# Expert blocks laid out in two steps, and the last routing cut into pieces between the blocks' chunks

## The diff under test

Blocks are laid out in two steps. `EARLY` = 17 blocks are pairs of 128 rows that the first three batches alone fill; they are laid out, and their rows and records loaded, without the last batch. The other 15 pairs and 8 singles are laid out from what is left. In the second stage the last half batch's attention output, routing and the second layout are cut into pieces (`TAIL`) that stand ahead of single chunks of the first nine blocks, on all engines, with PSUM bank 7 to themselves. The first routing is written out batch by batch, with GpSimd's scatters in six parts between the next batch's steps. Counts are made by one scan instead of eight additions; the first layernorm's scale and shift are folded into two passes. Buffers are placed anew, so that the records overlay no operand of the last attention turn. At the attention's start, three query parts go out as each is made, the first row maxima wait for twelve operand loads alone, and less is blanked ahead of the first chores.

```diff
-    PAIRS = ((TOPK * TOKENS - E) // P + 1) // 2
+    EARLY = -((E * (BLOCK - 1) - TOPK * N * (B - 1)) // BLOCK)
+    PAIRS = EARLY + ((TOPK * TOKENS - E) // P + E - BH * EARLY - E + 1) // 2
     BLOCKS = PAIRS + E
-    PAIRED, SINGLE = slice(0, PAIRS), slice(PAIRS, BLOCKS)
+    SECTIONS = [slice(0, EARLY), slice(EARLY, PAIRS), slice(PAIRS, BLOCKS)]
...
+                if b == B - 1:
+                    plan_parts((at + 211, at + 215, at + 219), "lay", 0, 0)
...
+        TAIL = [[] for _ in range(HC * EARLY)]
...
+        last_half, last_job = (NTEAM - 1, 1), JOBS[-1]
+        plan_tail([0], "route", JOBS[-2], ROUTE_STEPS - 1)
+        for step, slot in enumerate((0, 2, 4)):
+            plan_tail([slot], "finish", last_half, step)
+        for step, slot in enumerate((6, 8, 10)):
+            plan_tail([slot], "rows", (B - 1, 1), step)
+        for step, slot in ((0, 10), (1, 12), (2, 14), (3, 15), (5, 17), (6, 19), (7, 20), (8, 21), (9, 23), (10, 24), (11, 25)):
+            plan_tail([slot], "route", last_job, step)
+        plan_tail([26, 28, 30, 32], "route", last_job, ROUTE_STEPS - 1)
+        plan_tail([27, 29, 31], "lay", 1, 0)
+
+        def tail(k, i, c):
+            return TAIL[HC * i + c] if k and i < EARLY else []
...
+        def first_routing():
...
+            for b in range(1, B):
+                yield from steps(b, (2,))
+                yield from folds((3 * b - 2,))
+                yield from scatters(b - 1, 0)
+                yield from steps(b, (3, 4))
+                yield from scatters(b - 1, 1)
...
+                if b == B - 2:
+                    yield "lay", 0, 0, WHOLE
+                yield from scatters(b - 1, 5)
+            yield from steps(B - 1, (SCATTER,))
...
         def sync_experts(k):
...
+            early, late = [[j for j in JOBS if j[0] == k and (j[1] < B - 1) == e] for e in (True, False)]
+            Q.wait_ge(laid_out, 3 * k + 1)
+            if k == 0:
+                Q.wait_ge(fold_act, 1 + E)
+                Q.wait_ge(fold_dve, 4)
+                for job in early[1:]:
+                    sync_rows_written(job)
+            else:
+                Q.wait_ge(*att_bank.full(("score", (NTEAM - 1) * TURN - 1)))
...
+            for i in range(SLOTS):
+                sync_load_record(k, i)
+            for job in early:
+                sync_rows_written(job)
+            for i in range(SLOTS):
+                sync_load_rows(k, i)
+            for i in range(SLOTS, EARLY):
+                sync_next_block(k, i)
+
+            Q.wait_ge(laid_out, 3 * k + 2)
             for e in range(E):
                 at = Q.value_load(end_i[0:1, e:e + 1], min_val=0, max_val=E * REGION)
                 Q.dma_start(rows_dram[k][bass.ds(at, P), :], filler_dram[0:P, :]).then_inc(filler_out[k], 16)
+            Q.wait_ge(laid_out, 3 * k + 3)
+            for job in late:
+                sync_rows_written(job)
             Q.wait_ge(filler_out[k], 16 * (E + 1))
+            for i in range(EARLY, BLOCKS):
+                sync_next_block(k, i)
...
             for i in range(BLOCKS):
+                vector_tail(k, i, 0)
                 vector_clip(k, i, 0)
...
+                vector_tail(k, i, 1)
                 vector_clip(k, i, 1)
...
-            if n % (2 * HALF_UNITS) == 0:
-                TE.wait_ge(lefts_in[s], 16 * LEFT_LOADS * (i // OPERANDS + 1))
-                TE.wait_ge(rights_in[s], 16 * RIGHT_LOADS * (i // OPERANDS + 1))
+            if n == 0:
+                TE.wait_ge(first_pair_in, 16 * (FIRST_LEFTS + len(FIRST_RIGHTS)))
+            elif n == (HALF_UNITS // PAIR if i == 0 else i * 2 * HALF_UNITS):
+                TE.wait_ge(lefts_in[s], lefts_before(i))
+                TE.wait_ge(rights_in[s], rights_before(i))
...
-            pool_blank(0)
+            pool_blank_values(0)
+            pool_blank_left(0)
             for chore in PREPARED:
                 pool_chore(*chore)
+            pool_blank_right(0)
```

More of the change, by code:

```diff
@@ L240, in build_macaron @@
         first = ExitStack()
-        sets.extend(RouteSet(k, first) for k in range(1, B))
+        sets.extend(RouteSet(k, first) for k in range(1, B - 1))
+        beyond = sbuf("beyond_the_blocks", [P, 4096], owner=first)
+        sets.append(RouteSet(B - 1, first))
         VEC = 2 * E + 2 * E * HC + E
@@ L483, in build_macaron @@
         PLACINGS = 2 * NTEAM
-        chores = [[] for _ in range(NSCORES + 2 * TURN)]
+        chores = [[] for _ in range(NSCORES)]
         def plan(slot, what, which, step, part=WHOLE):
@@ L534, in build_macaron, with plan_tail @@
                 plan_parts(range(at + 207, at + 239, 2), "route", job, 12)
[L535 to L539, removed]
+                if b == B - 1:
+                    plan_parts((at + 211, at + 215, at + 219), "lay", 0, 0)
+        at = (NTEAM - 1) * TURN + BT * UNIT + 19
+        for k in range(ROUTE_STEPS - 1):
+            if k != 4:
+                plan(at + (0, 2, 4, 5, 5, 6, 7, 8, 9, 10, 11, 12)[k], "route", JOBS[-2], k)
+        TAIL = [[] for _ in range(HC * EARLY)]
+        def plan_tail(slots, what, which, step):
+            for k, slot in enumerate(slots):
+                TAIL[slot].append((what, which, step, (k, len(slots))))
+        last_half, last_job = (NTEAM - 1, 1), JOBS[-1]
[10 more added lines that the diff above has]
+            return TAIL[HC * i + c] if k and i < EARLY else []
         def fillings(what, which):
@@ L584, in build_macaron @@
                     plan_banks(*chore)
[L585 to L590, removed]
+        for slot in range(0, NSCORES, 2):
+            att_bank.plan(("score", slot))
+            att_bank.plan(("score", slot + 1))
+            for n in max_units(slot + 1):
+                att_bank.plan(("max", n), 2)
@@ L591, in build_macaron @@
             for chore in chores[slot] + chores[slot + 1]:
                 plan_banks(*chore)
[L594 to L606, removed]
+        for slot in TAIL:
+            for what, which, step, part in slot:
+                for at, name in fillings(what, which):
+                    if at == step and part[0] == 0:
+                        tail_bank.plan(name)
@@ new lines, in build_macaron, with steps, scatters, folds @@
+        SCATTER = ROUTE_STEPS - 1
+        def first_routing():
+            def steps(b, which):
+                if b < B:
+                    for k in which:
+                        yield "route", JOBS[b], k, WHOLE
+            def scatters(b, part):
+                yield "route", JOBS[b], SCATTER, (part, 6)
+            def folds(pieces):
+                for n in pieces:
+                    if n <= E:
+                        yield "fold", n, 0, WHOLE
+            yield from steps(0, range(6))
+            yield from steps(1, (0,))
+            yield from steps(0, (6,))
+            yield from steps(1, (1,))
+            yield from steps(0, range(7, SCATTER))
+            yield from folds((0,))
+            for b in range(1, B):
[4 more added lines that the diff above has]
+                yield from scatters(b - 1, 1)
+                yield from steps(b, (5,))
+                yield from folds((3 * b - 1, 3 * b))
+                yield from steps(b + 1, (0,))
+                yield from steps(b, (6,))
+                yield from scatters(b - 1, 2)
+                yield from steps(b + 1, (1,))
+                yield from steps(b, (7,))
+                yield from scatters(b - 1, 3)
+                yield from steps(b, (8, 9))
+                if b == B - 1:
+                    yield "folded", 0, 0, WHOLE
+                yield from scatters(b - 1, 4)
+                yield from steps(b, (10, 11))
+                if b == B - 2:
+                    yield "lay", 0, 0, WHOLE
+                yield from scatters(b - 1, 5)
+            yield from steps(B - 1, (SCATTER,))
@@ L716, in sync_attention @@
                 tiles = slice(half * HT, (half + 1) * HT)
-                for k in range(TOPK):
-                    Q.dma_start(mixed[k][:, tiles, :], results(0, 0)[:, tiles, k, :]).then_inc(mixed_first[half], 16)
+                Q.dma_start(first_mixed[:, tiles, :, :], results(0, 0)[:, tiles, :, :]).then_inc(mixed_first[half], 16)
             Q.dma_start(o_t[:, 0, 0:P], w_qkv).then_inc(w_att_in, 16)
@@ L858, in pool_program @@
             for n in range(2):
-                G.iota(blocks_i[:, n, PAIRED], pattern=[[1 + n, PAIRS]], base=0, channel_multiplier=0)
-                G.iota(blocks_i[:, n, SINGLE], pattern=[[1, E]], base=0, channel_multiplier=0)
+                for some, tiles in zip(SECTIONS, (BH, BH, 1)):
+                    G.iota(blocks_i[:, n, some], pattern=[[tiles if n else 1, some.stop - some.start]], base=0,
+                           channel_multiplier=0)
             G.iota(spares_i[:, :], pattern=[[1, BH]], base=RESULTS, channel_multiplier=BH)
@@ L865, in pool_program @@
             G.tensor_copy(filler[:, :, GOES].bitcast(I32), spares_i[:, :]).then_inc(pool_made, 1)
[L866 to L872, removed]
```

(129 more changed lines are left out.)

358 lines of the change are left out of this document (188 added, 170 removed).

## The program it belongs to

```python
def ffn(x):                       # 8 experts, top 2, hidden 512
    xf = layernorm(x) * ln_g + ln_b
    scores, idx = top_k(xf @ router_w, 2)
    gates = scatter(softmax(scores), idx)          # (tokens, 8)
    for e in range(8):
        h = layernorm(xf) * eg[e] + eb[e]
        x1 = h @ W1[e] + b1[e]
        x2 = clip(h @ W2[e] + b2[e], -20, 20)
        hid = clip(x1 * (x2 * sigmoid(x2)), -1e4, 1e4)
        out += gates[:, e] * clip(hid @ Wo[e] + bo[e], -1e4, 1e4)
    return out

def attention(x):                 # 16 heads of 8
    q = (x @ W_qkv.T) by heads
    return (softmax(q @ q.T / sqrt(8)) @ q) @ W_o.T

x = x + 0.5 * ffn(layernorm(x))
x = x + attention(layernorm(x))
x = x + 0.5 * ffn(layernorm(x))
```

## The kernel as it stood

| what | before |
|---|---|
| time, median of 3 runs | 1504.23 us (1501.38 to 1505.74) |
| profiled execution: its time, its span | 1502.27 us, 1500.5 us |
| TensorE (matmul) busy | 1251.2 us, 83% |
| DVE busy | 1172.9 us, 78% |
| ScalarE busy | 895.3 us, 60% |
| GpSimd busy | 506.9 us, 34% |
| TensorE's granted clock over the span | 0.945 |

### Its profile

One profiled execution on the slowest core, in us unless ns is written; L12 is line 12 of the kernel. 1 busy time (PEld: TensorE's weight loads), 2 busy tenths in 40 slices (PEclk: granted clock), 3 DMA queues, 4 the chain that ended last, 5 costly groups with the idle time before them and its releaser, 6 DMA issues.

```text
span 1500.5 us, 29407 instructions
## 1 busy us (share of the span) xinstructions
PE 1251.2 (83%) x10053; PEld 654.2 (44%) x10053; DVE 1172.9 (78%) x2286; ACT 895.3 (60%) x1874; POOL 506.9 (34%) x593
## 2 busy tenths in 40 slices
PE   2911999994269999999999999999999834999992
PEld 1911888884112222322322323223232213888882
DVE  6780888886398899889898888988989262888885
ACT  1300555553027888878778887788877711555552
POOL 2774233334512200233335324351043531333331
PEclk9999999998559999999999999999999956999996
DMA  7114445543220211102111011111100005445455
GB/s 240 36 52 140 164 182 187 198 188 108 71 76 3 83 35 35 33 16 70 34 37 49 14 54 35 29 39 32 34 3 2 30 24 169 158 186 190 181 207 193
DMA packets 67206, 135.58 MB, mean 90 GB/s; under 512 B 13362, under 2 KB 37012, under 8 KB 67028
## 3 DMA queue, kind: packets, MB, share of 16 engines
q1 hardware_dynamic: 58020, 116.18, 23.0%
q0 software_dynamic: 8704, 16.93, 3.2%
q10 hardware_dynamic: 336, 0.59, 0.1%
HBM read 47.35 MB, written 25.07 MB: 48 GB/s over the span
## 4 chain that ended last, share of the span: by engine, by line
PE 46%; DVE 17%; issue 4%; DMA 3%; ACT 3%; SPq 2%; POOL 1%; POOLq 0%; DVEq 0%; ACTq 0%
PE psum L1839 13%; DVE att_neg_part L1536 10%; PE psum L1815 7%; PE psum L1819 5%; PE psum L1796 4%; PE psum L1730 4%; PE psum L1732 4%; PE psum L1742 4%; DVE att_neg_part L1541 1%; ACT att_probs L1156 1%; DVE stats L1253 1%; ACT att_o_t L1174 1%; PE psum L1862 1%; DMA last_y<-y_dram 1%; DMA y_dram<-ffn_y,ffn_block_rows 1%
## 5 line engine op out<-in xcount | busy, mean ns | idle before, releaser
L1156 ACT ACTIVATE att_probs<-psum 128x512 f32<-128x512 f32 x1024 | 556.6, 596 | 120.7 <-PE psum L1821 90.8
L1536 DVE TENSOR_REDUCE att_neg_part<-psum 128x2 f32<-128x1024 f32 x439 | 530.0, 1223 | 76.6 <-PE psum L1797 63.2
L1839 PE MATMUL psum<-att_probs,att_values 128*16 128x256 f32 x4096 | 321.1, 385 | 6.8 <-ACT att_o_t L1174 4.2
L984 POOL DMA_INDIRECT y_dram<-ffn_y,ffn_block_rows x144 | 141.2, 980 | 325.0 <-ACT ffn_y L1131 300.2
L1113 ACT ACTIVATE ffn_silu<-ffn_x2c,ffn_rec 128x256 f32<-128x256 f32 (+1 forms) x320 | 154.7, 487 | 151.2 <-DVE ffn_x2c L1469 151.2
L1469 DVE TENSOR_SCALAR ffn_x2c<-psum,ffn_rec 128x256 f32<-128x256 f32 (+1 forms) x320 | 163.2, 513 | 89.6 <-PE psum L1732 85.7
L1796 PE MATMUL psum<-att_right,att_left 64*128 64x512 bf16 x512 | 198.3, 388 | 32.7 <-issue 21.0
L1815 PE MATMUL psum<-att_right,att_left 64*128 64x512 bf16 x512 | 199.0, 389 | 5.5 <-DVE att_neg_part L1536 5.5
L1818 PE MATMUL psum<-att_right,att_left 64*128 64x512 bf16 x512 | 199.0, 389 | 3.5 <-DVE att_neg_part L1536 1.7
L1797 PE MATMUL psum<-att_right,att_left 64*128 64x512 bf16 x512 | 198.9, 389 | 0.0
L1819 PE MATMUL psum<-att_right,att_left 64*128 64x512 bf16 x512 | 194.1, 379 | 0.0
(11 more groups left out here) (191 smaller groups left out, 1522.3 us busy)
## 6 DMA issues: line engine op xcount, KB each, us to landing
ffn_rec<-record SPq DMA_DIRECT2D x80, 776.5 KB, 3.7
ffn_block_rows<-rows_dram SPq DMA_DIRECT2D x64, 130.0 KB, 2.2
att_left<-q_parts_dram SPq DMA_DIRECT2D x64, 96.0 KB
att_right<-q_parts_dram SPq DMA_DIRECT2D x120, 48.0 KB
record<-in_L_ffn_W SPq DMA_DIRECT2D x16, 256.0 KB, 6.7
last_y<-y_dram SPq DMA_DIRECT2D x8, 512.0 KB, 7.6
att_right<-q_parts_dram SPq DMA_DIRECT2D x90, 32.0 KB
y_dram<-ffn_y,ffn_block_rows POOLq DMA_INDIRECT x144, 2.4
```

The lines of the kernel that those rows point to most:

```text
L1156: S.activation(probs[:, slot % PROBS, :], ring_bank(("score", slot))[:, :], ACT.Exp, scale=SCALE).then_inc(att_bank.by_act, 1)
L1536: last = V.tensor_reduce(out=neg_part[:, h % 2, keys, p::PAIR, t], in_=psum[:, low:high + 1, :], axis=AX.X, op=ALU.max, negate=True)
L1839: last = TE.matmul(value_bank[head * VS:head * VS + VW, q], values[:, b % 2, kt, team * TEAM + head, :], probs[:, (UNIT * n + j) % PROBS, ...
```

## Measured

The kernel now needs 3.8% less time.

The changed kernel takes 1446.03 us (median of 8 runs, 1443.14 to 1449.68) against 1502.81 us of the kernel before in the same session (8 runs): a ratio of 0.9622, 95% interval 0.9604 to 0.9640. That is 56.8 us less, where 60 were forecast.

What follows compares the result with a forecast made beforehand. Time is set by stages in a row, TensorE full inside expert stages, so gains lie in the gaps. Gap 51 - 6 - 12 = 33, plus clock 3, first stage 16, attention 8: 60 us, giving 1444 us, range 1420 to 1468.

Steps and rivals of the forecast that it cites:

- The gap: Before the second expert stage: early records and rows let experts start about 1 us after the value products; 51 us go.
- What the pieces cost: Second expert stage: 6 us of the last routing's products on TensorE and 12 us of waits for DVE come back.
- The clock: TensorE runs at half clock in the gap before the second expert stage; about 3 us gained.
- the prediction's way to a slower kernel: Second expert stage: pieces stall 25 us, half clock costs 51 more, block 17 is held 29; near 1531 us, chance 0.04.
- The first stage: First expert stage's start: waiting for 48 of 64 scatters saves about 20 us; six records ahead of rows leave 16.
- The attention: At its start, where TensorE idles 21.00 us: parts sent as made, fewer loads awaited and less blanking give 8 us.

## Review

### Why the prediction was right, and which of its terms were not

The time, 1446.0 us, lies 2 us from the 1444 forecast. The main cause was named and is shown: before the change, the second expert stage stood still between the attention's last value product and its first block, 51.6 us, for the last half batch's routing, a layout of all 40 blocks, filler writes and loads; laying out 17 blocks from three batches lets records and rows land before the attention ends, and the gap is -0.06 us. With that stage's loads put back behind the last layout, and its routing in one go, the kernel took 1470.0 us instead of 1446.0: 24 of the 56.8 us. With the routing in one go but the loads early it took 1455.7 us. So early loads are worth 14.3 us and the pieces 9.7 us more. The 14.3 us are a net: the early loads shorten the gap from 47.8 to 19.4 us and lengthen the stage from 216.4 to 231.2, in part by the hole at block 17 described below, which comes with them. Another 16.6 us come from the first stage (1462.7 us with its wait for the last batch put back); for the remaining 16 us, mostly the attention's, no run takes the change back alone.

**The gap (51 us forecast, 51.65 measured).** Right, because it was read as a stretch of TensorE's own timeline, from the last product before to the first behind, and not from TensorE's busy share.

**What the pieces cost (18 us forecast, about 11 measured).** The six groups of products that TensorE takes over from the last routing and the attention's end moved the next ones by 3.2 us, not 6: at half clock, in the gap, three of these groups had taken 2.05, 1.09 and 1.85 us, and among the blocks they take 1.05, 0.63 and 0.96. TensorE waited 8.1 us for DVE among the pieces, where 12 were forecast from a DVE busy 33 of 40 us without them. A second reading includes the clock: in the run without the hole at block 17 the stage took 231.1 us (1174.05 to 1405.12), 14 more than before the change, where 18 less 3 of clock were forecast. With most of the hidden tile's clip left out in nine blocks, the kernel took 1442.9 us and DVE was still 9 of 10 us busy; the mechanism is supported by this, but not settled.

**The clock (3 us gained forecast, some 4 lost).** This step had the wrong sign. The half clock of the old gap did go, but two new holes, 3.13 us among the pieces and 5.67 us at block 17, each brought a stretch at half clock behind it (granted 0.84 and 0.81 in the 20 us around the first). Weighting the stretches by their granted clock, the stage after loses about 7.8 us, 3.2 of them behind block 17, and the first 41 us of it before lost 3.7. Without that hole, which is the next term, the clock gives back nothing and costs about 1 us.

**Block 17 (no term forecast, some 15 us measured).** This is the step that was missing from the sum. That the late layout, filler and loads hold block 17 stood only in the prediction's way to a slower kernel, at 29 us, and the sum put it at nothing. SyncE issues in program order: behind block 16's loads it spends 10.2 us on eight filler writes and waits for them to land, in both stages. TensorE waited 4.87 and 5.67 us, and slowed to half clock behind each. With the same writes spread ahead of blocks 13 to 16 the kernel took 1430.4 us, 15.6 us less, and both waits were gone. The trace of the kernel before had the price: eight filler writes kept SyncE 9.89 and 9.58 us there. Six block buffers look like 34 us of work in hand, but a load waits for the scatter of the block six before it: the rows of block 16 were issued at 202.22 us in the first stage and used at 211.53, only 9.3 us later. The writes (10.1 us) and the landing of the last of them (2.6 us) are more than that.

**The first stage (16 us forecast, 17.4 measured).** The forecast was 20 us saved by waiting for 48 of 64 scatters, less 4 for loading six records ahead of the first rows. Both were too small, and that they cancelled is luck. SyncE issues the first record 30.5 us sooner (106.19 instead of 136.72 us): besides the 16 scatters not waited for, the reordered routing sends its first scatter 9.8 us sooner (29.61 instead of 39.41 us). From that issue to the first block it takes 17.5 us, where the old order, one record and then rows, took 4.35, so the loads cost 13 us more. With the wait for the last batch's scatters put back the first block started at 140.67 us and the kernel took 1462.7 us: not waiting carries the gain, and the sooner routing alone only pays for the dearer loads (14.6 us in that run, 10.3 more than in the old order). The stage itself, up to its last transpose, then took 5.2 us longer than before, for the hole at block 17.

Most of the loads' price is the issuing: six records of 776.5 KB each stand 11.2 us ahead of the first rows on SyncE. The Trainium skill's page "DMA: Bandwidth & Descriptors", section "Queues, rings and completion order", says that on each DMA engine descriptors are consumed in ring order. No run here shows by itself what that costs: behind six records the first block started 6.3 us after the rows' issue in the changed kernel (117.38 us), but 3.4 us after it with the wait put back (137.31 us), close to the 3.0 us behind one record before the change (138.06 to 141.07).

**The attention (8 us forecast at its start, none inside).** The start gave 7.2 us, about as forecast; which edit there brought it (parts sent as they are made, fewer loads waited for, less blanking), no run separates. Inside it another 5.5 us came that had no term; 4.1 of them had come by the value copy half way through the last turn. The routings lie in the attention's slots, and their counts are one scan of 0.3 us now instead of eight additions (1.6 us in all); that this is the source is an inference, no run shows it alone.

Forecasts that were too low (the attention, the pieces) and too high (the clock, block 17) nearly cancelled: 60 against 56.8 us. The total was closer than the terms, and that is luck too.

### What to carry to other kernels

Price a gap between stages as a stretch on the engine that is full on both sides, then ask of every wait behind it whether the first blocks need all of what it waits for; here three of four batches were enough for 17 of 40 blocks. When late work is slipped into a running pipeline, walk through each queue's program order at the place where early and late join: an engine that only issues can be the one that stops the pipeline, and 10 us of issuing between two loads, once in each stage, cost 15.6 us together. Count the lead of such loads in time, from issue to use, and not in buffers. The spare time of the second-busiest engine, per block, gives a first estimate of how many pieces a block can take; here it gave 12 us of waits, and 8.1 were measured.

### What the runs showed of the hardware that was not expected

A short hole cost TensorE more than its length here. In both expert stages TensorE waited at block 17, 4.87 and 5.67 us. Behind the 5.67 us wait, the products of 1290 to 1301 us in the changed kernel:

```profile
L1932 PE MATMUL psum<-ffn_block_t,ffn_rec 128*128 128x256 f32 x4 | 2.1, 634 | 0.0
L1934 PE MATMUL psum<-ffn_block_t,ffn_rec 128*128 128x256 f32 x4 | 2.1, 634 | 0.0
...
L1887 PE MATMUL psum<-identity,ffn_block_rows 128*128 128x128 f32 x2 | 0.7, 448 | 5.7 <-DMA ffn_rec<-record 5.7
```

The first two groups take 634 ns each, where the median of these products in that stage is 379 ns. The two holes of 10.5 us together were worth 15.6 us when they were taken away. The Trainium skill's page "TensorE: Matmul & The Clock Gate", section "What's actually happening", calls the slow clock the default that activity releases. The trace agrees: the granted clock was 0.50 from 1296 to 1300 us, behind the 5.67 us wait, and 1.00 from 1200 to 1230 us, where no wait was longer than 1.99 us.

The scatters and filler writes also have a price in issuing: where scatters of 128 rows follow each other on GpSimd they go out 1.26 us apart (0.96 us busy, 0.30 us of issue) in both kernels, and eight filler writes with addresses read from a tile took SyncE 10.2 us, some 1.3 us each.
